# A two-layer graph kernel: layer 2 taken up in another order, and its first values multiplied in by a second pick matrix

## What was changed

ScalarE no longer multiplies the rows z_first by their values. VectorE makes two pick matrices for each job, one of ones and one of values, and TensorE multiplies each half of the gathered rows with its own, two products of 128 columns in place of one of 256. In layer 1 the edge list of a tile comes earlier in TensorE's order and its places and indices earlier in VectorE's; on ScalarE the check of the words comes after the second part's signs. Layer 2 takes its pairs in the order 24 to 31, then 0 to 23, on all engines and for the stores of the output, with its ring buffers counted by the position in that order. There are 42 unread products ahead of layer 2's sums where there were 20, and two behind each pair where there was one.

```diff
+    FIRST_PAIR = JOBS // 4 * 2
+        pick_value = pair("pick_value", [P, P])
...
+        def late_pair(j):
+            return (FIRST_PAIR + j) % PAIRS
...
-            for t in range(TILES):
-                g, s, w = t // 2, t // 2 % SRING, t % RING2
-                if t % 2 == 0:
-                    need(pool, sums2_ready, g - SRING + 1)
-                    z_gather(z_shared[:, s, :], g, SHARED, N, row_limit, shared_gathered[s])
-                need(pool, sums2_ready, (t - RING2) // 2 + 1)
-                z_gather(z_full[:, w, :], g, t % 2 * 2 + 1, N, row_limit, full_gathered[w])
+            for j in range(PAIRS):
+                g, s = late_pair(j), j % SRING
+                need(pool, sums2_ready, j - SRING + 1)
+                z_gather(z_shared[:, s, :], g, SHARED, N, row_limit, shared_gathered[s])
+                need(pool, sums2_ready, j - RING2 // 2 + 1)
+                for i in range(2):
+                    w = (2 * j + i) % RING2
+                    z_gather(z_full[:, w, :], g, 2 * i + 1, N, row_limit, full_gathered[w])
...
             def first_sums(k):
-                need(pe, first_scaled, k + 1)
+                need(pe, first_gathered[k % ZRING], (k // ZRING + 1) * 16)
                 need(pe, first_picked, k + 1)
                 need(pe, first_added, k - 1)
-                nc.tensor.matmul(sums2[k % 2][:, 0:2 * F], pick_first[k % 2][:, :], z_first[:, k % ZRING, :],
+                nc.tensor.matmul(sums2[k % 2][:, 0:F], pick_first[k % 2][:, :], z_first[:, k % ZRING, 0:F],
+                                 start=True, stop=True)
+                nc.tensor.matmul(sums2[k % 2][:, F:2 * F], pick_value[k % 2][:, :], z_first[:, k % ZRING, F:2 * F],
                                  start=True, stop=True).then_inc(first_summed, 1)
...
                     row_sums((n - 3) // 2)
+                if n < TILES:
+                    edge_list(n)
                 if n >= 4:
                     x1_transposed(n - 4)
                 if n + 1 < TILES:
                     fold(n + 1, 1)
-                if n < TILES:
-                    edge_list(n)
                 if n >= 4:
                     z_of(n - 4)
...
-            def sums_of(g):
-                v, to = g % 2, pair_sums[g % 3]
-                need(pe, edge_step, g - 2)
-                need(pe, pick2_ready, g + 1)
-                need(pe, rows_scaled, g + 1)
+            def sums_of(j):
+                g, v, to = late_pair(j), j % 2, pair_sums[j % 3]
+                need(pe, edge_step, j - 2)
+                need(pe, pick2_ready, j + 1)
+                need(pe, rows_scaled, j + 1)
...
                     if t >= JOBS:
                         nc.tensor.matmul(to[:, i, :, :], pick_late[v][:, i, :], z_late[:, t - JOBS, :],
                                          start=False, stop=False, skip_group_check=True)
-                    last = nc.tensor.matmul(to[:, i, :, :], pick_full[v][:, i, :], z_full[:, t % RING2, :],
+                    last = nc.tensor.matmul(to[:, i, :, :], pick_full[v][:, i, :], z_full[:, (2 * j + i) % RING2, :],
                                             start=False, stop=True, skip_group_check=True)
                 last.then_inc(sums2_ready, 1)
-                unread_products(1)
+                unread_products(2)
 
             pe.wait_ge(own_ready, TILES)
             pe.wait_ge(first_added, JOBS)
             pe.wait_ge(var_ready, TILES)
-            unread_products(20)
-            for g in range(PAIRS):
-                sums_of(g)
-                if g == 1:
+            unread_products(42)
+            for j in range(PAIRS):
+                sums_of(j)
+                if j == 1:
...
-            def first_by_value(k):
-
-                need(act, pick_ready, k // 2 + 1)
-                need(act, first_gathered[k % ZRING], (k // ZRING + 1) * 16)
-                rows = z_first[:, k % ZRING, F:2 * F]
-                nc.scalar.activation(rows, rows, ACT.Copy, scale=vals[:, k // 2, k % 2 * 2:k % 2 * 2 + 1])\
-                    .then_inc(first_scaled, 1)
-
             for q in range(PARTS):
                 signs(0, q)
             for n in range(TILES + 3):
                 if n + 1 < TILES:
                     signs(n + 1, 0)
-                if n < TILES:
-                    words_below_zero(n)
                 if n >= 8 and n % QUAD == 0:
                     z_store((n - 8) // QUAD)
                 if n + 1 < TILES:
                     signs(n + 1, 1)
+                if n < TILES:
+                    words_below_zero(n)
...
-                for k in jobs_of(n - 1):
-                    first_by_value(k)
...
             def first_pick(k):
+                g, b = k // 2, k % 2 * 2
                 need(dve, first_summed, k - 1)
-                ve.tensor_scalar(pick_first[k % 2][:, :], row_no[:, :], rec[:, k // 2, k % 2 * 2, ROW:ROW + 1], None,
-                                 ALU.is_equal).then_inc(first_picked, 1)
+                ve.tensor_scalar(pick_first[k % 2][:, :], row_no[:, :], rec[:, g, b, ROW:ROW + 1], None, ALU.is_equal)
+                ve.tensor_scalar(pick_value[k % 2][:, :], row_no[:, :], rec[:, g, b, ROW:ROW + 1], vals[:, g, b:b + 1],
+                                 ALU.is_equal, ALU.mult).then_inc(first_picked, 1)
...
                     entries(n)
+                diagonal_in(n, 1)
+                if n < TILES:
+                    places(n)
                 for k in jobs_of(n - 3):
                     first_add(k)
-                diagonal_in(n, 1)
                 if 3 <= n < TILES + 3:
                     moments(n - 3)
                 if n < TILES:
-                    places(n)
+                    indices(n)
+                diagonal_in(n, 2)
                 if n >= 4:
                     x1T_copy(n - 4)
                 if n >= 2 and n % 2 == 0 and n < TILES + 2:
                     value_picks(n // 2 - 1)
                 for k in jobs_of(n - 2):
                     first_pick(k)
-                if n < TILES:
-                    indices(n)
-                diagonal_in(n, 2)
                 if n >= 4:
                     z_copy(n - 4)
```

More of the change, by code:

```diff
@@ L219, in two_layer_graph_kernel @@
              "scale_step", "x1_ready", "x1T_made", "x1T_ready", "z_made", "z_ready", "own_step", "own_ready")]
-        (first_scaled, first_picked, first_summed, first_added) = [
-            sem(n) for n in ("first_scaled", "first_picked", "first_summed", "first_added")]
+        (first_picked, first_summed, first_added) = [
+            sem(n) for n in ("first_picked", "first_summed", "first_added")]
         (rows_scaled, pick2_ready, sums2_ready, node_ready, norm2_step, var2_ready, std2_ready, scale2_step,
@@ L321, in _ @@
                 sp.dma_start(z_pairs[:, g // 4, g % 4, :, :], zq[1][:, g % 2 * 2:g % 2 * 2 + 2, :]).then_inc(z_landed[1], 16)
-            for q in range(TILES // QUAD):
-                sp.wait_ge(result_ready, QUAD * (q + 1))
+            for k in range(TILES // QUAD):
+                q = late_pair(2 * k) // 2
+                sp.wait_ge(result_ready, QUAD * (k + 1))
                 sp.dma_start(out_quads[:, q // 2, q % 2, :, :], partial[:, QUAD * q:QUAD * (q + 1), 0:F])\
@@ L586, in sums_of @@
                     nc.tensor.matmul(to[:, i, 0, :], ident[:, :], partial[:, t, 0:F], start=True, stop=True)
-                    need(pe, even_shared2, (g + 1) * i)
+                    need(pe, even_shared2, (j + 1) * i)
                     shared = nc.tensor.matmul(to[:, i, :, :], pick_shared[v][lo:lo + LAST, :],
-                                              z_shared[lo:lo + LAST, g % SRING, :], start=False, stop=False,
+                                              z_shared[lo:lo + LAST, j % SRING, :], start=False, stop=False,
                                               skip_group_check=True)
@@ L735, in _, with rows_by_value @@
                     signs(n + 1, 3)
-                for k in jobs_of(n - 1):
-                    first_by_value(k)
-            def rows_by_value(g):
-                need(act, shared_gathered[g % SRING], (g // SRING + 1) * 16)
-                rows = z_shared[:, g % SRING, F:2 * F]
+            def rows_by_value(j):
+                g = late_pair(j)
+                need(act, shared_gathered[j % SRING], (j // SRING + 1) * 16)
+                rows = z_shared[:, j % SRING, F:2 * F]
                 nc.scalar.activation(rows, rows, ACT.Copy, scale=vals[:, g, SHARED:BLOCKS])
-                for t in (2 * g, 2 * g + 1):
-                    b = t % 2 * 2
+                for i in range(2):
+                    t, w = 2 * g + i, 2 * j + i
                     if t >= JOBS:
@@ L747, in rows_by_value, with above_zero, deviation2 @@
                         rows = z_late[:, t - JOBS, F:2 * F]
[L748 to L751, removed]
+                        nc.scalar.activation(rows, rows, ACT.Copy, scale=vals[:, g, 2 * i:2 * i + 1])
+                    need(act, full_gathered[w % RING2], (w // RING2 + 1) * 16)
```

(67 more changed lines are left out.)

## The computation

```python
N, F = 8192, 128                      # adj is N x N, about three non-zeros in a row
x1 = layernorm(x + 0.9 * (adj @ x) + 0.1 * h)                                   # layer 1
pos, neg = (adj > 0), (adj < 0)
node = relu(concat([pos @ x1, neg @ x1]) @ node_weight + node_bias)
edge = (adj @ x1) @ edge_weight + edge_bias
out = layernorm(x1 + node + edge)                                               # layer 2
```

## The kernel as it stood

| | before |
|---|---|
| time, median of 3 runs | 1018.59 us (1014.6 to 1023.47) |
| the profiled execution: its time, its span | 1022.23 us, 1020.5 us |
| TensorE busy | 854.7 us (84%) |
| VectorE busy | 570.3 us (56%) |
| ScalarE busy | 617.1 us (60%) |
| GpSimd busy | 489.1 us (48%) |
| mean granted TensorE clock | 0.803 of full speed |
| mean rate of the transfers | 310 GB/s |

### Its profile

The page is one execution under the profiler, slowest core; times in us unless marked ns, Lnnn a source line. Parts: engine busy times, 40 slices in busy tenths (PEclk is TensorE's granted clock), DMA queues, the critical chain, the costliest instruction groups (busy, mean ns, idle before and its releaser), DMA issues.

```text
span 1020.5 us, 17877 instructions
## 1 busy us (share of the span) xinstructions
PE 854.7 (84%) x6062; PEld 578.8 (57%) x6062; DVE 570.3 (56%) x2950; ACT 617.1 (60%) x738; POOL 489.1 (48%) x510
## 2 busy tenths in 40 slices
PE   2797898888878877888888888878888879999997
PEld 1565566556555655665655555655566436556564
DVE  1455666556566555575656556656656554444455
ACT  4887777768678767777767666765667112222232
POOL 2344434345444433355545445555545666455451
PEclk9988979779898988897878687887878885555569
DMA  8999999999999999999999999998983232222222
GB/s 343 412 406 407 410 407 408 409 411 406 407 408 409 406 407 405 373 386 403 408 359 403 379 347 349 360 396 328 352 332 119 72 92 72 73 64 71 68 63 66
DMA packets 68797, 316.24 MB, mean 310 GB/s; under 512 B 16536, under 2 KB 25452, under 8 KB 35936
## 3 DMA queue, kind: packets, MB, share of 16 engines
q1 hardware_dynamic: 48624, 281.89, 69.5%
q0 software_dynamic: 17920, 25.31, 8.4%
q10 hardware_dynamic: 2160, 7.87, 1.9%
HBM read 308.69 MB, written 12.58 MB: 315 GB/s over the span
## 4 chain that ended last, share of the span: by engine, by line
PE 39%; DMA 32%; POOL 8%; DVE 8%; ACT 7%; issue 6%; SPq 1%; ACTq 0%; DVEq 0%; POOLq 0%
DMA big<-in_adj 21%; PE bank L481 7%; DMA z_first<-z_rows,col 7%; PE bank L588 7%; PE bank L596 6%; ACT big L684 6%; POOL vals L407 4%; PE bank L521 3%; PE bank L464 3%; DMA vals<-in_adj,at 3%; POOL gathered L417 3%; PE bank L586 3%; PE bank L524 2%; PE bank L508 2%; PE bank L502 1%
## 5 line engine op out<-in xcount | busy, mean ns | idle before, releaser
L684 ACT ACTIVATE big<-big 128x2048 fp8e4<-128x2048 f32 x256 | 485.8, 1902 | 82.3 <-DMA big<-in_adj 79.4
L481 PE MATMUL bank<-big,bit_of 128*128 128x256 fp8e4 x2048 | 317.0, 306 | 101.3 <-ACT big L684 101.0
L407 POOL DMA_INDIRECT vals<-in_adj,at x160 | 160.3, 1002 | 362.6 <-DVE at L889 333.0
L481 PEld LDWEIGHTS bank<-big,bit_of 128*128 128x128 bf16 x2048 | 216.8, 110 | 182.6 <-ACT big L684 124.1
L417 POOL DMA_INDIRECT gathered<-in_x,col x160 | 160.8, 1005 | 48.7 <-issue 48.7
L423 POOL DMA_INDIRECT big<-z_rows,col x110 | 110.7, 1007 | 84.4 <-PE bank L596 56.2
L464 PE MATMUL bank<-bit_of,ident_b 128*128 128x512 bf16 x363 | 146.8, 436 | 0.0
L757 ACT ACTIVATE big<-bank 128x256 f32<-128x256 f32 x32 | 12.3, 383 | 127.8 <-PE bank L596 127.8
L829 DVE MAX8 keys<-bank 128x8 f32<-128x256 f32 x128 | 48.8, 423 | 59.9 <-PE bank L481 59.8
L1030 DVE TENSOR_SCALAR big<-row_no,rec 128x128 f32<-128x128 f32 x110 | 25.1, 290 | 94.6 <-PE bank L596 94.6
L905 DVE SCALAR_TENSOR_TENSOR r<-bank,xg 128x128 f32<-128x128 f32 x64 | 18.4, 288 | 105.0 <-PE bank L524 105.0
(11 more groups left out here) (135 smaller groups left out, 1243.1 us busy)
## 6 DMA issues: line engine op xcount, KB each, us to landing
big<-in_adj SPq DMA_DIRECT2D x256, 1024.0 KB, 16.0
z_rows<-zq ACTq DMA_DIRECT2D x15, 512.0 KB, 8.6
xg<-in_x SPq DMA_DIRECT2D x8, 512.0 KB, 13.0
hg<-in_L_gnn_h SPq DMA_DIRECT2D x8, 512.0 KB, 18.1
out<-partial SPq DMA_DIRECT2D x16, 256.0 KB, 2.6
vals<-in_adj,at POOLq DMA_INDIRECT x160
gathered<-in_x,col POOLq DMA_INDIRECT x160, 5.9
big<-z_rows,col POOLq DMA_INDIRECT x110, 2.8
```

The costliest lines, as they stand in the source:

```text
L407: gp.indirect_dma_start(out=vals[:, g, b:b + 1], out_offset=None, in_=adj_values, in_offset=bass.IndirectOffsetOnAxis(ap=at[v][:, b:b + 1] ...
L481: last = nc.tensor.matmul(words[i][:, hf * WORDS:(hf + 1) * WORDS], bit_of[:, j, :], sg[n % SIGNS][:, k * WORDS:(k + 1) * WORDS], start=False,
L684: nc.scalar.activation(sg[n % SIGNS][:, :], A[n % QUARTERS], ACT.Sign, scale=LIFT, saturate=False).then_inc(signed, 1)
```

## Forecast, written ahead of the run

The adjacency's transfers were taken to bound layer 1, and TensorE at 1.2 GHz layer 2. From 1018.6 us, 12 for layer 1 and 54 for layer 2 came off and 8 went back: about 961 us, range 935 to 998 us.

## Timing with the edit

New time over old: 0.925, so faster.

| | before | after |
|---|---|---|
| time, median of 4 runs | 1017.5 us (1014.6 to 1023.5) | 941.6 us (938.5 to 945.5) |
| ratio | | 0.925, 95% interval 0.919 to 0.931 |
| span of the profiled execution | 1020.5 us | 936.8 us |
| mean granted TensorE clock | 0.803 | 0.862 |
| TensorE busy | 854.7 us | 801.7 us |

A forecast was written before the change was run, and what follows sets the result against it.

The forecast's parts named there:

- the lower clock: Layer 2: waiting 4.12 us for first gathers drops TensorE to 1.2 GHz; ending that makes the sums 54 us shorter.
- The allowance of 8 us: Layer 2: 8 us taken off the 54 us gain for a spell at the lower clock.
- The pace of GpSimd: Layer 2, pairs other than the late ones: three gathers of 1.007 us, each with 0.3 us of issue, 3.9 us a pair.
- the closed gap: Ahead of layer 2's sums: 42 unread products fill about 9.4 us, where twenty fill 4.49 us, and close the gap.
- The forecast's fear: Layer 2: GpSimd waits, 0.5 us a pair, keep the clock down; with layer 1 stalls about 1032 us; slower by over 1% 0.06.
- a third of what the transfers' rate lacked: Layer 1, adjacency transfers beside layer 2's first sums: of 12% lacking over some 290 us, a third returns, 12 us.
- the wait move to TensorE: Layer 1: ScalarE's 62.7 us wait for gathered rows goes to TensorE, half a tile later, mostly covered by the transfers.
- a stall on TensorE: Layer 1, in the slower case of about 1032 us: edge lists moved ahead stall TensorE as much as the scalings gave back.

## Looking back

### Why the prediction was right, and where its sizes were off

The forecast was 961 us, with a range of 935 to 998 us; the kernel took 941.6 us, 19 us less than forecast. The main cause of the gain is TensorE's clock in layer 2: it ran at 1.2 GHz there before and runs at 2.4 GHz now, and what follows layer 1 takes 53.3 us less. Some 7 of the 19 us lie in that term, most of the rest in layer 1's.

**Layer 2, the lower clock.** The forecast said that a wait for the first gathers had put TensorE at 1.2 GHz, that more unread products would bridge it, and that the sums would then run at 2.4 GHz until GpSimd paced them. That is what happened. Before, TensorE waited 4.12 us, and the granted clock was 0.50 from about 833 to 989 us, although TensorE was busy all the time from the first sum on: the sums of 32 pairs took 179.6 us. After, it did not wait, the clock was 1.00, and they took 125.4 us. From the seam of the layers (the product that adds up the counts of entries, with which layer 1 ends on TensorE) to the end it is 53.3 us less. With layer 1 changed alone (either of its parts, layer 2 as before) the clock fell after the same wait and what follows the seam took 194.5 and 196.2 us, as before, so nothing of the 53 us comes from layer 1.

The Trainium skill, page "TensorE: Matmul & The Clock Gate", section on the HAM clock gate, says that the array's clock is halved by default and that activity releases it, and its section on HAM oscillation that a wait for a transfer, if it is long enough, puts it back. The trace agrees on the wait: 4.12 us without a product, and 0.50 from the next ones on. It doesn't agree that being busy, as the profile's records count it, is enough to release it: before, TensorE was busy for 148 of 148 us and stayed at 0.50.

**The allowance of 8 us.** The forecast had 54 us at best and took 8 us off for a spell at the lower clock. There was no such spell; the allowance is the mis-sized part of this term, 46 us against 53.3 us measured. Even a spell costs less. With 20 products ahead in place of 42, all else changed, the wait came back (3.90 us) and the clock was low for some 16 us, yet the kernel took 944.5 us, 2.9 us more, which is within the spread of the runs (3.7 us more after the seam, by the traces): TensorE is faster than GpSimd at 2.4 GHz, and makes the time up.

**The pace of GpSimd.** The forecast had 3.9 us a pair from three gathers of 1.007 us and 0.3 us of issue each. Measured were 3.97 us a pair, with gathers of 1.017 us. The late pairs (those that hold the tiles 50 to 63, with a third product for each tile) came every 4.24 us, forecast 4.25.

**Closing the gap or bringing the clock back.** The forecast put the gain down to the closed gap, with the late pairs first as a help. Each is enough without the other. With the pairs in order, 42 unread products ahead and two behind each pair, the kernel took 943.5 us. With the late pairs first, 20 products ahead and one behind, the gap was there and the clock fell, but it came back about 12 us after the first late product, and the kernel took 945.5 us. With the second product behind each pair alone it came back only after some 70 us, and the kernel took 959.9 us. What the second product adds to the other two edits isn't settled: with the 42 ahead alone two of four runs took 940.7 and 940.9 us, and two 980.1 and 992.1 us, at lower mean clocks, without a trace of them; with the second product beside the 42 all four took 941.5 to 946.4 us. The forecast's fear, that short waits for GpSimd let the clock fall, did not come true in any trace; in those two runs it may have. Nor do the runs show why some of the work brings the clock back and other work, as unbroken, does not: they show only which did.

**Layer 1.** The step that was mis-sized: a third of what the transfers' rate lacked over 290 us, 12 us of about 35, was to come back. The seam came 30.4 us earlier in the profiles; the medians leave some 23 us. Of the 30.4 us 27.4 are in the last signs of the adjacency (784.5 to 757.1 us), since the rate went from 359 to 402 GB/s between 600 and 700 us, with the DMA engines full again: two thirds or more of what was lacking came back, not one. ScalarE had waited 53.8 us for gathered rows between 480 and 760 us while the adjacency lay ready (2.5 us of waiting for it); after, it waited 71.3 us for the adjacency. A queue that stands still in front of the signs delays the buffers they free, and so the next transfers. The forecast also had the wait move to TensorE. Little of it did: ahead of these products TensorE idled 9.3 us between 480 and 760 us before, 12.6 us with the scaling alone moved and 1.1 us after the whole change.

**The order of the edge lists.** The forecast counted it only as a danger, a stall on TensorE. It was a second remedy for the same wait. With the kernel before and the new order alone, the seam came 24.9 us earlier and ScalarE's wait for the gathered rows went from 53.8 to 20.6 us; with the moved scaling alone it came 23.6 us earlier. By medians they were worth 13.6 and 19.6 us, with intervals that overlap. In the profiles they don't add up: either one alone brings the transfers to 397 or 399 GB/s, nearly full. The order works by a longer start of the gathers: in every second tile ScalarE had mostly come to the scaling 2.0 to 2.7 us after the first gather was issued; with the new order it came 3.9 to 8.4 us after it, while such a gather takes some 6.2 us to land. It also took ScalarE's wait in the check of the words from 18.6 to 5.2 us; what each of the reordered engines gave was not separated.

### What to carry to other kernels

Before pricing an engine that is busy all the time, look at its clock: 148 us of unbroken work on TensorE here were work at half speed, begun by one wait of 4 us, and both cheap filler in front of it and heavier pairs taken first ended that. An in-order engine that frees the buffers of the main stream should not wait for another transfer that may be late; move the waiting instruction to an engine, or a place in the queue, where the data has long arrived. When two edits relieve the same wait, measure each alone, since their gains need not add.

### What the runs showed of the hardware that was not expected

- TensorE stayed at 1.2 GHz through long unbroken work: 148 us before (busy 148.00 of 148.00 us), and 148 us again with the values alone moved in layer 1.
- It came back to 2.4 GHz some 4 to 12 us after the first pair with a third product per tile began its late product, in five traces (before 982.8 to about 989 us; values moved alone 959.0 to 962.5; layer 1's order alone 958.2 to about 965; 20 products ahead 810.8 to 818.5; late pairs first alone 810.0 to 821.5). With two unread products behind each pair and no late product it came back after some 70 us, with one such product not at all before the late pairs, for 148 us.
- Once at 2.4 GHz it stayed there although it idled for 14% of the time (13.8 of 100 us, with 42 products ahead alone), in waits of about 0.6 us. That is the trace of one run; two others of the same kernel took 980.1 and 992.1 us at lower mean clocks.
